# Ternary weight preparation moved from a stage of its own into the attention blocks

## The edit

The second stage is gone. Its work is cut into 128 pieces of 128x1024 weights, and each attention block has four places on each queue at which one piece stands: 64 pieces of absolute sums (ScalarE, in blocks 0 to 23) and 64 pieces of rounding (GpSimd compares with the lower threshold, VectorE compares with the upper and subtracts; blocks 8 to 31). Blocks 8 to 23 alternate between the two kinds, blocks 24 to 31 have four roundings each. SyncE loads a piece into one of two buffers once the piece two before is done. ScalarE stores a rounded piece to HBM (wq8), and SyncE loads the whole back over the parts of WBIG that the projections no longer need. The feed-forward stage's buffer YB also lies in WBIG. The scratch space for the descriptors of GpSimd's own transfers is set to 4096 bytes.

```diff
-    nc = bass.Bass("TRN2", target_bir_lowering=False)
+    nc = bass.Bass("TRN2", target_bir_lowering=False,
+                   dynamic_dma_scratch_size=4096)
...
+    dwq = nc.dram_tensor("wq8", [128, 32768], BF16, kind="Internal").ap()
...
+    WBIG = psb("WBIG", (128, 65536), BF16)
...
+    WST = s1("WST", (128, 2 * 1024))
+    GB = s1("GB", (128, 1024), BF16)
+    WT8 = s1("WT8", (128, 2 * 1024), F8)
+    WSUM = s1("WSUM", (128, 68))
...
+    def wsrc(c):
+        if c < 32:
+            return w1v[:, c // 4, (c % 4) * 1024:(c % 4 + 1) * 1024]
+        return w2v[:, c - 32, :]
+
+    psteps = [("abs", c) for c in range(32)]
+    for c in range(32):
+        psteps += [("abs", 32 + c), ("tern", c)]
+    psteps += [("tern", 32 + c) for c in range(32)]
+    PPER = 128 // NB
+    IS = (NB // 4, 3 * NB // 4)
+
+    def prep_steps(i, pos):
+        if not 0 <= i < NB:
+            return range(0)
+        n0 = PPER * i + pos * PPER // 4
+        return range(n0, n0 + PPER // 4)
+
+    def wst(n):
+        return WST[:, (n % 2) * 1024:(n % 2 + 1) * 1024]
+
+    def wt8(c):
+        return WT8[:, (c % 2) * 1024:(c % 2 + 1) * 1024]
...
+    W1F = WBIG[:, 0:16384].bitcast(F8)
+    W2F = WBIG[:, 16384:32768].bitcast(F8)
...
-        for kind, b in (("g0", i - 1), ("g1", i - 1), ("q", i + 1),
+        for kind, b in (("g0", i - 1), ("g1", i - 1), ("s", i), ("q", i + 1),
                         ("ln", i + 2), ("k", i + 1)):
-            if has(b):
+            if has(b) and (kind != "s" or i in IS):
                 tbo[(kind, b)] = len(tbo) + 1
...
+        def load_w(i, pos):
+            for n in prep_steps(i, pos):
+                if n >= 2:
+                    pk, pc = psteps[n - 2]
+                    if pk == "abs":
+                        s.wait_ge(a_ab, pc + 1)
+                    else:
+                        s.wait_ge(v_tn, pc + 1)
+                s.dma_start(out=wst(n), in_=wsrc(psteps[n][1])
+                            ).then_inc(d_wl[n % 2], 16)
...
         for i in range(-1, NB + 1):
+            load_w(i, 0)
+            load_w(i, 1)
+            if i == NB - 1:
+                s.wait_ge(t_pj, 12 * NB)
+                s.wait_ge(d_w8[0], 16 * 16)
+                s.wait_ge(d_w8[1], 16 * 16)
+                s.dma_start(out=WBIG[:, 0:16384], in_=dwq[:, 0:16384]).then_inc(d_w1f, 16)
             if has(i + 3):
                 load_x(i + 3)
...
+            load_w(i, 2)
             if has(i + 2):
                 load_q(i + 2)
+            load_w(i, 3)
+            if i == NB:
+                s.wait_ge(d_w8[0], 16 * 32)
+                s.wait_ge(d_w8[1], 16 * 32)
+                s.dma_start(out=WBIG[:, 16384:32768],
+                            in_=dwq[:, 16384:32768]).then_inc(d_w2f, 16)
...
+        s.wait_ge(d_zr, 32)
+        s.wait_ge(d_w1f, 16)
...
+        def prep(i, pos):
+            for n in prep_steps(i, pos):
+                kind, c = psteps[n]
+                if kind == "abs":
+                    continue
+                w = c // 32
+                g.wait_ge(v_thr, w + 1)
+                g.wait_ge(d_wl[n % 2], 16 * (n // 2 + 1))
+                if c >= 1:
+                    g.wait_ge(v_tn, c)
+                g.tensor_scalar(GB[:], wst(n), WSC[:, 4 + w:5 + w], None,
+                                op0=ALU.is_lt).then_inc(w_neg, 1)
...
+            prep(i, 0)
             if has(i):
...
                                 NEGH[:, 0:16], op=ALU.pow).then_inc(p_rs, 1)
+                prep(i, 1)
                 g.wait_ge(v_s, 2 * b + 2)
...
                     op=ALU.mult).then_inc(p_gc, 1)
+            prep(i, 2)
+            prep(i, 3)
             if has(i - 1):
...
                 scores(i, 2)
+                if i in IS:
+                    t.wait_ge(v_ws, IS.index(i) + 1)
+                    t.wait_ge(a_tb, tbo[("s", i)] - 1)
+                    t.matmul(PS[:, 3584:3585], ONESF[:], WSUM[:, 65:66],
+                             start=True, stop=True).then_inc(t_tb, 1)
             if pj:
...
         def tev(kind, b, dst):
             s.wait_ge(t_tb, tbo[(kind, b)])
-            s.activation(dst, TB, AF.Identity).then_inc(a_tb, 1)
+            src = PS[:, 3584:3585] if kind == "s" else TB
+            s.activation(dst, src, AF.Identity).then_inc(a_tb, 1)
+
+        def prep(i, pos):
+            for n in prep_steps(i, pos):
+                kind, c = psteps[n]
+                if kind == "abs":
+                    s.wait_ge(d_wl[n % 2], 16 * (n // 2 + 1))
+                    s.activation(wst(n), wst(n), AF.Abs,
+                                 accum_out=WSUM[:, c:c + 1]).then_inc(a_ab, 1)
+                elif c >= 1:
+                    store8(c - 1)
+
+        def store8(c):
+            s.wait_ge(v_tn, c + 1)
+            s.dma_start(out=dwq[:, c * 512:(c + 1) * 512],
+                        in_=wt8(c).bitcast(BF16)).then_inc(d_w8[c % 2], 16)
 
         for i in range(-2, NB + 1):
...
                 oev(i, 0)
+                if i in IS:
+                    tev("s", i, WSUM[:, 64:65])
+            prep(i, 0)
             if pj:
...
                 oev(i, 3)
+            prep(i, 1)
             if pj:
...
                 evac(i + 1, 9)
+            prep(i, 2)
             if at:
...
                 evac(i + 1, 11)
+            prep(i, 3)
+            if i == NB - 1:
+                store8(63)
             if wb:
...
+        def prep(i, pos):
+            for n in prep_steps(i, pos):
+                kind, c = psteps[n]
+                if kind == "abs":
+                    continue
+                w = c // 32
+                if c % 32 == 0:
+                    v.wait_ge(a_tb, tbo[("s", IS[w])])
+                    v.tensor_scalar(WSC[:, w:w + 1], WSUM[:, 64:65],
+                                    1.0 / (DH * D), 1e-5, op0=ALU.mult,
+                                    op1=ALU.max)
+                    v.drain()
+                    v.tensor_scalar_mul(WSC[:, 2 + w:3 + w], WSC[:, w:w + 1], 0.5)
+                    v.tensor_scalar_mul(WSC[:, 4 + w:5 + w], WSC[:, w:w + 1],
+                                        -0.5).then_inc(v_thr, 1)
+                    if w == 0:
+                        v.wait_ge(d_cw, 48)
+                        v.tensor_scalar_mul(CW[:], CW[:], WSC[:, 0:1])
+                    v.drain()
+                if c >= 2:
+                    v.wait_ge(d_w8[c % 2], 16 * (c // 2))
+                v.wait_ge(w_neg, c + 1)
+                v.scalar_tensor_tensor(wt8(c), wst(n), WSC[:, 2 + w:3 + w], GB[:],
+                                       op0=ALU.is_gt, op1=ALU.subtract,
+                                       saturate=False).then_inc(v_tn, 1)
+
...
             pj, at, wb, ln = has(i + 1), has(i), has(i - 1), has(i + 2)
+            if i in IS:
+                w = IS.index(i)
+                v.wait_ge(a_ab, 32 * (w + 1))
+                v.reduce_sum(WSUM[:, 65:66], WSUM[:, 32 * w:32 * w + 32],
+                             axis=AX.X).then_inc(v_ws, 1)
             if at:
                 mask(i, 0)
...
                 v.bn_aggr(SA1[:, q + 12:q + 14], SA1[:, q:q + 12]).then_inc(v_l1, 1)
+            prep(i, 0)
             if at:
...
                                  bank(3 + k)).then_inc(v_s, 1)
+            prep(i, 1)
             if pj:
...
                 rope_b(KR[:, (b % 2) * D:(b % 2 + 1) * D]).then_inc(v_kr, 1)
+            prep(i, 2)
             if at:
...
                     op=ALU.mult).then_inc(v_og, 1)
+            prep(i, 3)
             if i == 0:
...
     ctx1.close()
 
-    ctxf = ExitStack()
...
-    def prep_vector(v):
...
-    with nc.Block() as blk2:
-        blk2.tensor(prep_tensor)
-        blk2.vector(prep_vector)
-        blk2.sync(prep_sync)
-    ctxp.close()
...
-    YB = s3_("YB", (128, 2 * 32 * YW), BF16)
+    YB = WBIG[:, 32768:65536]
...
+                if i == 0 and o == 0:
+                    t.wait_ge(d_w2f, 16)
                 if i == 0 and o >= 2:
```

More of the change, by code:

```diff
@@ L76, in build_program @@
     ptB = PT[:, 1024:2048]
+    WBIG = psb("WBIG", (128, 65536), BF16)
+    CW = psb("CW", (128, 96))
+    CB = psb("CB", (128, 32))
+    IDENTF = psb("IDENTF", (128, 128))
+    ONESF = psb("ONESF", (128, 128))
+    WSC = psb("WSC", (128, 8))
     ctx1 = ExitStack()
@@ L80, in build_program @@
         nc.sbuf_tensor(nm, list(shape), dt)).ap()
-    WBIG = s1("WBIG", (128, 65536), BF16)
     WQ = WBIG[:, 0:8192]
@@ L114, in build_program @@
     SS = s1("SS", (128, 2 * 48))
+    WST = s1("WST", (128, 2 * 1024))
+    GB = s1("GB", (128, 1024), BF16)
+    WT8 = s1("WT8", (128, 2 * 1024), F8)
+    WSUM = s1("WSUM", (128, 68))
+    ZR = s1("ZR", (2, 8))
     def sem(name):
@@ L134, in build_program @@
     a_ln2, p_x1 = sem("a_ln2"), sem("p_x1")
+    d_cw, d_zr, v_zr = sem("d_cw"), sem("d_zr"), sem("v_zr")
+    d_wl = [sem("d_wl0"), sem("d_wl1")]
+    d_w8 = [sem("d_w80"), sem("d_w81")]
+    d_w1f, d_w2f = sem("d_w1f"), sem("d_w2f")
+    a_ab, v_ws, v_thr, w_neg, v_tn = (sem("a_ab"), sem("v_ws"), sem("v_thr"),
```

(51 more changed lines are left out.)

## The computation

```python
def weight_quant(w):
    scale = 1.0 / jnp.clip(jnp.mean(jnp.abs(w)), 1e-05)
    return jnp.clip(jnp.round(w * scale), -1, 1) / scale
def act_quant(x):
    scale = 127.0 / jnp.clip(jnp.max(jnp.abs(x), axis=-1, keepdims=True), 1e-05)
    return jnp.clip(jnp.round(x * scale), -128, 127) / scale

# attention, per sequence and head: q, k with rotary embedding, chunks of C rows
o_inter = einsum(q * dq, S); A = einsum(q, k) * Dmat; o_intra = einsum(A, v)
S = gC * S + einsum(k * dkv, v)
attn = (rmsnorm(o) * g_norm_w * silu(g)) @ Wo

# feed-forward: w1 is (4096, 1024), w2 is (1024, 4096)
h = silu(depthwise_conv1d(bit_linear(x, w1), conv_w, conv_b))
ffn = bit_linear(h, w2)            # bit_linear uses act_quant and weight_quant

x = x + layernorm(attn(layernorm(x)))
x = x + layernorm(ffn(layernorm(x)))
```

## Where the time went without the edit

| what | value |
|---|---|
| profiled execution, its own time | 2664.49 us |
| span of the profiled core | 2663.0 us (cores: 2650.8 to 2663.0) |
| busy over the span | PE 78%, DVE 66%, ACT 47%, POOL 19% |
| 100 to 1100 us (attention) | PE 990.90, DVE 616.71, ACT 606.27, POOL 309.90 us busy; granted clock 1.00; 80 GB/s |
| 1200 to 1300 us (second stage) | PE 0.00, DVE 68.56, ACT 0.00, POOL 0.00 us busy; 324 GB/s |
| attention: ACT, 128x1024 from f32 | 1.20 us each |
| attention: POOL, add of 128x1024 in f32 | 2.13 us each |

### One profiled run, no edit

The page is one execution under the profiler, slowest core; times in us unless marked ns, Lnnn a source line. Parts: engine busy times, 40 slices in busy tenths (PEclk is TensorE's granted clock), DMA queues, the critical chain, the costliest instruction groups (busy, mean ns, idle before and its releaser), DMA issues. The chain is left out here.

```text
span 2663.0 us, 37102 instructions; the slowest of 8 cores (2650.8 to 2663.0 us)
## 1 busy us (share of the span) xinstructions
PE 2068.3 (78%) x11695; PEld 1054.9 (40%) x11904; DVE 1760.0 (66%) x2351; ACT 1245.5 (47%) x1758; POOL 510.0 (19%) x593
## 2 busy tenths in 40 slices
PE   0799999999999999940001678787878887879887
PEld 0355555555555555520001433333333433334454
DVE  1366666666666666526896677787868787868775
ACT  0456656666666666520002555454545454545441
POOL 1123333333333333320000001011111111111113
PEclk7899999999999999975555789898989999999998
DMA  9822222222222222129671000111111011110011
GB/s 173 155 70 80 80 80 80 80 80 80 80 80 80 80 80 80 56 52 336 234 240 41 25 32 33 33 48 48 48 48 48 25 56 40 40 48 32 32 48 48
DMA packets 71358, 208.24 MB, mean 78 GB/s; under 512 B 14315, under 2 KB 14571, under 8 KB 69887
## 3 DMA queue, kind: packets, MB, share of 16 engines
q1 hardware_dynamic: 64943, 189.08, 22.4%
q0 software_dynamic: 6224, 16.78, 4.0%
HBM read 189.05 MB, written 33.56 MB: 84 GB/s over the span
## 5 line engine op out<-in xcount | busy, mean ns | idle before, releaser
L274 PE MATMUL PS<-WBIG,XT 128*128 128x512 bf16 x2967 | 709.4, 382 | 59.6 <-DMA WBIG<-wv 36.4
L1012 PE MATMUL PS<-W2F,YB 128*128 128x512 fp8e4 (+2 forms) x2112 | 515.5, 390 | 78.0 <-DVE YB L1162 78.0
L997 PE MATMUL PS<-XQF,W1F 128*128 128x512 bf16 (+2 forms) x2232 | 510.5, 374 | 27.3 <-DVE A L1156 22.5
L274 PEld LDWEIGHTS PS<-WBIG,XT 128*128 128x128 bf16 x3072 | 290.2, 98 | 352.1 <-issue 63.6
L1132 DVE SCALAR_TENSOR_TENSOR A<-PS,CW,A 128x510 f32<-128x510 f32 (+2 forms) x288 | 197.7, 686 | 250.7 <-ACT A L1056 249.5
L1012 PEld LDWEIGHTS PS<-W2F,YB 128*128 128x128 bf16 (+2 forms) x2112 | 229.0, 110 | 325.9 <-issue 119.0
L997 PEld LDWEIGHTS PS<-XQF,W1F 128*128 128x128 fp8e4 x2304 | 234.6, 103 | 267.9 <-issue 58.6
L1056 ACT ACTIVATE A<-PS,CB,CW 128x510 f32<-128x510 f32 (+2 forms) x288 | 208.4, 723 | 210.5 <-PE PS L997 210.3
L360 PE MATMUL PS<-WBIG,OGT 128*128 128x512 bf16 x992 | 240.8, 381 | 4.3 <-ACT OGT L474 1.4
L1068 ACT ACTIVATE YB<-A 128x510 bf16<-128x510 f32 (+2 forms) x288 | 165.8, 576 | 118.2 <-DVE A L1156 117.6
L1156 DVE SCALAR_TENSOR_TENSOR A<-PS,CW,A 128x510 f32<-128x510 f32 (+2 forms) x288 | 198.3, 689 | 17.6 <-DVE A L1132 0.5
(11 more groups left out here) (121 smaller groups left out, 2852.6 us busy)
## 6 DMA issues: line engine op xcount, KB each, us to landing
WSTG<-w2t SPq DMA_DIRECT2D x16, 2048.0 KB, 13.2
WSTG<-w1t SPq DMA_DIRECT2D x10, 2048.0 KB, 31.6
XL<-x SPq DMA_DIRECT2D x32, 512.0 KB, 5.0
XS<-x SPq DMA_DIRECT2D x32, 512.0 KB, 4.6
x1s<-XS SPq DMA_DIRECT2D x32, 512.0 KB, 3.1
X1L<-x1s SPq DMA_DIRECT2D x32, 512.0 KB, 3.4
XR<-x1s SPq DMA_DIRECT2D x24, 512.0 KB, 4.1
y<-XR SPq DMA_DIRECT2D x24, 512.0 KB, 2.6
```

The costliest lines, as they stand in the source:

```text
L274: mm = t.matmul(bank(n % 3), XT[:, (b % 2) * D + c * 128: (b % 2) * D + (c + 1) * 128], W[:, c * wm + off:c * wm + off + 512], start=(c == ...
L997: mm = t.matmul(hbank(st)[:, 0:n2], W1F[:, c * 4096 + k * 128: c * 4096 + (k + 1) * 128], xqf(w, c, 0, n2), start=(c == 0), stop=(c == 7))
L1012: mm = t.matmul(obank(o)[0:m, hf * 512:(hf + 1) * 512], ych(w, c, 128 * j, 128 * j + m), W2F[:, c * 1024 + hf * 512: c * 1024 + (hf + 1) * ...
```

## On the chip

Run time went up by 4.4%.

The changed kernel took 2785.14 us (median), the kernel before 2663.6 us beside it: slower, ratio 1.0445 (95% interval 1.0407 to 1.0483). The forecast was 2568 us and faster. The medians here count every execution, while the ratios leave out those in a slower state that befalls every kernel (here one of four, 2866.22 us; the other three took 2776.34 to 2791.41 us). The profiled execution after had a time of 2791.41 us and a span of 2789.8 us, 126.8 us above the span of before (2663.0).

The account below looks back on a forecast made before the run. TensorE was taken to set attention's pace (busy 990.9 of 1000 us). 2663 - 234 + 132 + 10 + 6 = 2577 us, lowered to 2568 for waits taken up; 8 times in 10 between 2480 and 2625.

Parts of the forecast that it names:

- the rest: Attention blocks outside the 24 with rounding: 10 us for eight with sums alone, 6 us for the last without projections.
- slack: Attention blocks: part of the added waits may be taken up, lowering the sum from 2577 to 2568 us.
- The stage that goes: Between attention's last store and the first feed-forward load: 236.9 us nearly without TensorE work, about 234 us go.
- The chain: 24 attention blocks: pieces delay K's rotation, a load, statistics and normalisation; TensorE's second transpose waits about 5.5 us.
- The size of the chain: The 24 attention blocks with rounding pieces: about 5.5 us lost in each, 24 x 5.5 = 132 us.
- the last block: Last attention block, the one without projections: about 6 us lost.
- The forecast's own counter-case: 24 blocks: GpSimd comparison 4 us, two or three times in the chain, 11 us lost each, about 2710 us; slower: 0.08.
- The eight blocks with sums alone: Attention blocks with sums but no rounding: about 1.2 us lost each, 10 us in the sum.

## Review

### Why the prediction was wrong

The prediction said: the stage between attention and feed-forward goes (234 us), each of the 24 attention blocks with rounding work loses 5.5 us to a chain of waits, the rest costs 16 us, slack takes up 9 us, so 2568 us. The kernel took 2785.14 us, 4.45% more than before. **The main cause is where the pieces stand in the program order of the queues**: 16 blocks with two roundings each took 45.25 us instead of 33.4, the next six 48.4. With the same operations on the same engines, but the pieces of those 16 blocks put where no chain waits for them, the blocks took 33.9 us and the kernel 2593.04 us, 0.9727 of the kernel before.

- **The stage that goes: right.** (The forecast's 236.9 us between store and load are 237.0 by its own rows.) From the last normalisation to the first feed-forward load it was 240.6 us before and 6.6 after: 234.0 us gone. The feed-forward part kept its time, and the reloads of the rounded weights hid.
- **The chain: right in kind.** The forecast named it: a second piece on VectorE that waits for a comparison behind GpSimd's power operation, with the rotation of K behind it; a load that SyncE issues only behind the tables which that rotation releases; statistics, normalisation and TensorE's second transpose behind the fourth piece. All of these waits are in the trace after, and TensorE's wait at the end is 9.14 us. Issuing the fourth piece's load ahead of the tables on SyncE, and nothing else, brought the 16 blocks to 40.9 us and the kernel to 2689.74 us.
- **The size of the chain: the step that failed.** The term was 24 x 5.5 = 132 us. Measured, 16 blocks lost 189 us, seven more 100 us and the last two iterations 19 us, 308 us in all against 138 forecast (132, and 6 for the last block); nothing of the 9 us taken off for slack shows. The blocks with four roundings, which the forecast gave the same 5.5 us, lost 14.9 us each. Four things were missing in a block with two roundings, which lost 11.8:
  - GpSimd's comparison of 128x1024 took 2.87 us. The forecast gave it 1.5 us, on the ground that the add of that size took 2.13 us and has one operand more. An operation's time was inferred from a neighbour; the row of the add was no upper bound. It stands in the chain twice. With the comparison on VectorE (0.75 us), which also shortens the operation of the next point, the kernel took 2607.03 us.
  - VectorE's second operation, 1.12 us in the forecast, took 1.28 us alone and 2.84 us when GpSimd's product of the state ran beside it; in one of these blocks the product began at 764.27 and ended at 766.17, the operation began at 764.40 and ended at 767.24. In each of the 24 blocks the second piece met this product. The Trainium skill (SBUF — State Buffer, SBUF: two separate sides) says that VectorE's operations with two SBUF inputs and GpSimd share a port pair that one holds for a whole instruction; the trace agrees, with 2.84 against 1.28 us. The kernel before had shown the like, which the forecast overlooked: there the same product met the rotation's last step, whose first half took 1.96 us and the second 0.41.
  - With both, the rotation of K began 12.5 us after VectorE's reduction over the squared outputs, and 4.7 us after it in the kernel before: 7.8 us later, where the forecast had 4.7. The statistics began 25.9 us after that reduction instead of 16.1, so 9.8 us later, where the forecast had about 6.
  - TensorE's clock was left out. Over 11.7 of these blocks TensorE was idle for 9.0 us and busy for 36.3 us a block; before, 0.2 and 33.2 us. So 3.1 of the 11.8 us were longer work, not the wait. Slower matmuls behind each wait are a part of it: eight transposes took 1.01 us behind a wait of 9.14 us and 0.61 us ahead of it, and the granted clock of the stretch was 0.90 instead of 1.00, a mean of the two levels of 1.2 and 2.4 GHz. In windows of half a microsecond TensorE worked for 4.1 us of each block at the lower level, which costs some 2 us (an estimate, half of that time); the remaining 1 us is not explained. With the pieces in better places the granted clock was 0.99. The Trainium skill (TensorE: Matmul & The Clock Gate, Part 1: The HAM clock gate) has the engine at half its clock when it has been idle; the trace agrees with that reading, with 0.50 at the end of the wait (786 us) and 1.00 before it and after it (781 and 791 us).
- **The forecast's own counter-case is the one that came**, though not by its numbers: it had the comparison at 4 us, a loss of 11 us a block and 2710 us, and a chance of 8 in 100 for slower. The comparison took 2.87 us, the loss was 11.8 us, and the start came on top. The chance was too small: the comparison had no row of before on GpSimd, VectorE's operation had one (4.48 us for four times the columns) but none beside GpSimd's product, and both came out longer than estimated.
- **The start: not seen.** The first normalisation came 40.3 us later on the profiled core and about 29 us later on six of the eight. SyncE's queue held, ahead of the first tables for K, a load of 4096 biases of 4 bytes each; its issue took 78.37 us beside the weight loads (4.47 us in the kernel before, where it stood in the second stage, ahead of the large loads), and a store of a row of zeros 30.58 us. TensorE waited 30.90 us for the rotation of K in consequence. Moved behind the fourth iteration's store, these loads let the first normalisation come at 169.5 to 171.3 us on the eight cores instead of 194.5 to 208.1, and the kernel took 2766.63 us, with 13 us given back where they then stood. So some 25 us of the late start are these loads; the further 10 to 12 us on two cores stay open. The smaller space for GpSimd's descriptors, put alone into the kernel before, cost nothing: 2660.33 us.
- **The eight blocks with sums alone: right in size.** Six of them cost 13.0 us on the profiled core and 1.6 to 13.0 us over the eight cores; 10 had been forecast for eight.

What stays open: the blocks with four roundings (48.4 us) were not tried by themselves with other places. They took 45.8 us with the fourth piece's load issued earlier, 42.3 us with the fourth piece behind the statistics and 38.8 us with the comparison on VectorE. On the trace their first piece stands ahead of VectorE's reduction, and one of ScalarE's copies out of TensorE's results waits 3.44 us behind the store of that piece, which fits the same cause but is not shown by an experiment.

### What to carry to other kernels

Spreading work over idle engines costs nothing only if each piece stands, on every queue that it touches (also the one that only issues loads), behind the last operation that the block's chain still needs from that queue; a piece one line too early makes the whole chain wait for the piece's own load and for its other engine. Before placing pieces, mark on the timeline the idle gaps of each queue and check that a piece's inputs are there when its gap opens; when a piece moves, ask whose chain it now stands in. An operation that no row of the profile has, on the engine and with the neighbours it will have, is worth a bound with a wide upper side; and where the profile has another operation beside the same neighbour, its time there against its time alone gives a first measure.

### What the runs showed of the hardware that was not expected

- A comparison with a scalar on GpSimd took 2.87 us for 128x1024, longer than the add of two tensors of that size (2.12 us), and 4.53 us beside a product on VectorE; on VectorE it took 0.75 us.
- VectorE's operation with two SBUF inputs took 2.84 us beside GpSimd's product (1.90 us), 1.28 us alone.
- A load of 16 KB in pieces of 4 bytes held the issuing queue for 78.37 us while the 16 DMA engines were busy throughout (share 1.07 on the profile's scale), 4.47 us at a share of 0.43 and 5.64 us in the kernel that issues it later, at 0.29 around it: everything behind it in program order waited as long.
- Waits of 9 us in each block of 45 brought the granted clock of TensorE to 0.90 over the stretch (0.89 to 0.90 on the eight cores), with 4.1 us of work in each block at the lower level.
